# Two-expert routing behind a graph propagation: the second bias of an expert tile rides with its weights, and VectorE adds it

## The chip, the cores and the metric

The kernel runs on one core of a Trainium2 chip. The metric is the device time of one execution in microseconds, and the median of three is 822.98 (822.23 to 824.63). The core has TensorE (PE; PEld is its weight load), VectorE (DVE), ScalarE (ACT), GpSimd (POOL), and SyncE (SP), which here does nothing but issue transfers.

## What is computed

`x` is 4096 rows of 128 features and `adj` a 4096 by 4096 mask. The first half is a graph layer: a softmax over the edges, applied twice to the features. Its result is added to `x`. The second half, which the change touches, is a mixture of 8 experts of which every row takes 2:

```python
logits = xn @ Wr + br
top_vals, top_idx = top_k(logits, 2)
w = softmax(top_vals)
for e in range(8):
    h = gelu(xn @ W1[e] + b1[e])
    y_e = h @ W2[e] + b2[e]
    y = y + y_e * w_full[..., e, None]
```

A row has 128 features, the hidden layer `h` 256. `b2[e]`, 128 numbers for each expert, is the second bias.

## The kernel before, in words

**The two passes.** The graph layer runs over 8 superblocks of 512 columns (`S` = 8), each over 32 row blocks taken in 16 pairs (`p` = 0 to 15). One row block of one superblock is a unit: 32 units to a superblock. For a unit ScalarE (L661) and VectorE (L972) each write a 128 by 512 tile of masks into a ring of four, and TensorE multiplies with them (`sums`, 16 matmuls of 128 columns in the second pass, L1540). The second pass is where the mixture is interleaved: while superblock `s` is summed, the rows of superblock `s-1` are finished, normed and routed by VectorE, in pieces placed by hand after particular pairs.

**The tiles.** Rows of superblocks 0 to 5 are routed: they are scattered by expert to `z_dram` (POOL, L580), and worked on as tiles of 128 rows of one expert. Two superblocks make a group `k` (`PH` = 3 groups), a group has `NT` = 23 tiles, so there are 69. Each goes through these steps, and a round does a different step of three successive tiles:

- SP's `load_tile` (L423) loads 64 KB of rows (L428) and 256 KB of the expert's `W1` and `W2` (L430) into buffer `n % RT`, with `RT` = 6. It waits on `ty_done`, that is for TensorE to be done with the tile six back. `value_load` reads the row and the expert from a table in front of each of the two issues.
- In round `r` TensorE turns tile `r` (`turn_tile`, L1637, two transposes), makes the hidden layer of tile `r-1` (`hidden_tile`, L1647, six matmuls), and the rows of tile `r-2` (`rows_tile`, L1659, two fp32 matmuls of four records in all, and L1662, three matmuls for the bias).
- VectorE copies the turned tile out of PSUM (`turned_tile`, L1360). ScalarE applies the gelu (`gelu_tile`, L754, two instructions), copies the result out of bank 7 (`result_tile`, L775) and issues its store to `y_dram` (`store_tile`, L780).

The bias matmuls of L1662 have only 8 partitions: `owned[k]` holds, for each tile, a column of eight with a one at its expert, and `b2p` is `b2` cut into three bf16 parts. VectorE makes the parts in `route_constants` (L1139 to L1147) and the column in `tile_tables` (L1302).

**What sets the order.** `ROUNDS` fixes after which unit a round stands. Groups 0 and 1 have a round after every second unit, from pair 4 of superblock 3 (group 0) or 5 (group 1) to pair 12 of the next. Group 2 has one after every unit, from pair 4 of superblock 7 to the end. TensorE does round `u` behind unit `u`; ScalarE and VectorE do it behind the masks of unit `u + 4` (`tile_round(... - RING)`). All three run strictly in program order.

**Around it.** `w_dram` holds each expert's packed weights, one run of 2 KB for each of 128 partitions. SP writes it once, early in the second pass (L417 and L419), waits for `pack_out`, then for the tables and the scattered rows (L434 and L435), and begins to load tiles. Results are gathered back by POOL (`gather_rows`, L591, 16 indirect transfers of 64 KB for each group), and VectorE adds them in (`add_routed`, L1374). Superblocks 6 and 7 are worked on densely at the end (L1691, L1706), when no tile is left.

Of the kernel before, what the change touches and what calls it, by code (L numbers as in the profile page):

```python
# [26 lines left out]
P = 128  # L27
N = 4096
F = 128
# [3 lines left out]
S = T // SB  # L33
# [3 lines left out]
E = 8  # L37
H = 256
HH = H // P
# [10 lines left out]
NT = (2 * CAP + E * (P - 1)) // P  # L50
ROWS = E * CAP + 2 * W
RT = 6
# [15 lines left out]
def program(nc, x, adj, h0, a, temp, gamma, beta, Wr, br, W1, b1, W2, b2, out):  # L68
    with ExitStack() as ctx:
# [14 lines left out]
        w_dram = nc.dram_tensor("w_dram", (E, P, 2 * H), F32, kind="Internal").ap()  # L84
# [65 lines left out]
        wtile = [spare[:, 8 + 2 * n:10 + 2 * n, 0:2, :] for n in range(RT)]  # L150
        w1t = [spare16[:, 8 + 2 * n, 0:2, :] for n in range(RT)]
        w2t = [spare[:, 9 + 2 * n, 0:2, :] for n in range(RT)]
        ztile = [spare16[:, 20 + n, 1, :] for n in range(RT)]
        ytile = [spare[:, 20 + n, 0, :] for n in range(RT)]
# [6 lines left out]
        owned = [b[0:E, 112:124].bitcast(BF16) for b in tab]  # L161
# [32 lines left out]
        b2p = [t1[0:E, 0, F:F + 64].bitcast(BF16), t1[0:E, 0, F + 64:2 * F].bitcast(BF16), t1[0:E, 1, F:F + 64].bitcast(BF16)]  # L194
        b2rest = scr[0:E, 8 * NT:8 * NT + F]
# [121 lines left out]
        def _(sp):  # L317
# [103 lines left out]
            sp.wait_ge(pack_out, 48)  # L421

            def load_tile(k, i):  # L423
                n = k * NT + i
                if n >= RT:
                    sp.wait_ge(ty_done, n - RT + 1)
                first_row = sp.value_load(itab[k][0:1, 1, i:i + 1])
                sp.dma_start(ztile[n % RT], z_dram[k % 2][ds(first_row, P), :]).then_inc(tile_in[n % RT], 16)  # L428
                owns = sp.value_load(itab[k][0:1, 0, i:i + 1])
                sp.dma_start(wtile[n % RT], w_dram[ds(owns, 1)].rearrange("o p (j c w) -> (o p) j c w", j=2, c=2)  # L430
                             ).then_inc(tile_in[n % RT], 16)
# [191 lines left out]
        def _(act):  # L623
# [133 lines left out]
            def tile_round(unit):  # L757
                if unit in ROUNDS:
                    k, r = ROUNDS[unit]
                    if 0 <= r - 3:  # L760
                        store_tile(k, r - 3)
                    if 0 <= r - 1 < NT:
                        gelu_tile(k, r - 1)
                    if 0 <= r - 2:
                        result_tile(k, r - 2)
                    if r == NT + 1:
                        store_tile(k, NT - 1)

            def result_tile(k, i):

                n = k * NT + i
                act.wait_ge(ty_done, n + 1)
                if n >= RT:
                    act.wait_ge(y_out[n % RT], n // RT * 16)
                nc.scalar.activation(ytile[n % RT], bank[7][:, 0:F], ACT.Copy).then_inc(ty_ready, 1)  # L775
# [58 lines left out]
        def _(dve):  # L834
# [298 lines left out]
            def route_constants():  # L1133
                dve.wait_ge(zero_out, ZEROS * 16)
                nc.vector.tensor_scalar(first, iota[:], float(CAP), None, ALU.mult)
                nc.vector.tensor_scalar(multiples, iota[:], float(P), None, ALU.mult)
                nc.vector.tensor_tensor(upto, iota[:].unsqueeze(1).to_broadcast([P, E, E]),
                                        iota[:].unsqueeze(2).to_broadcast([P, E, E]), ALU.is_le)
                nc.vector.tensor_copy(b2p[0], b2s[:])  # L1139
                dve.drain()  # L1140
                nc.vector.tensor_tensor(b2rest, b2s[:], b2p[0], ALU.subtract)
                dve.drain()
                nc.vector.tensor_copy(b2p[1], b2rest)
                dve.drain()
                nc.vector.tensor_tensor(b2rest, b2rest, b2p[1], ALU.subtract)
                dve.drain()
                nc.vector.tensor_copy(b2p[2], b2rest)  # L1147
                dve.drain()
# [139 lines left out]
            def tile_tables(k):  # L1288
# [13 lines left out]
                nc.vector.tensor_scalar(owned[k][:, 0:NT], expert[0:E], here[0:E], None, ALU.is_equal)  # L1302
# [59 lines left out]
            def tile_round(unit):  # L1362
                if unit in ROUNDS:
                    k, r = ROUNDS[unit]
                    if r < NT:
                        turned_tile(k, r)

# [134 lines left out]
        def _(pe):  # L1502
# [148 lines left out]
            def rows_tile(k, i):  # L1651
                n = k * NT + i
                pe.wait_ge(th_ready, n * HH + HH)
                if i == 0:
                    pe.wait_ge(tables_ready, k + 1)
                if n:
                    pe.wait_ge(ty_ready, n)
                for c in range(HH):
                    mm = nc.tensor.matmul(bank[7][:, 0:F], htile[n % 2][:, c, :], w2t[n % RT][:, c, :],  # L1659
                                          start=(c == 0), stop=False)  # L1660
                for c in range(3):
                    mm = nc.tensor.matmul(bank[7][:, 0:F], owned[k][:, i:i + 1].to_broadcast([E, P]), b2p[c],  # L1662
                                          start=False, stop=(c == 2))
                mm.then_inc(ty_done, 1)
# [128 lines left out]
```

## Time and profile before

| | |
|---|---|
| median of three executions | 822.98 us |
| the profiled execution, its own time | 826.0 us |
| its span in the trace | 824.3 us |
| mean granted clock of TensorE | 0.989 |
| PE busy | 745.1 us, 90% |
| PEld busy | 706.6 us, 86% |
| DVE busy | 648.2 us, 79% |
| ACT busy | 634.9 us, 77% |
| POOL busy | 239.9 us, 29% |
| bytes moved | 141.41 MB |

The span begins with the first instruction of the trace. The clock is a share of full speed, 2.4 GHz. A matmul's recorded duration contains its way through the array, so successive matmuls overlap in the records, and the cost of one in a row of many is the distance between the starts. An engine's idle time is in square brackets behind an instruction, with what ended it. The trace's windows give, for a stretch, the busy time of each engine, the clock, the share of time in which the 16 DMA engines were busy, and the rate they moved.

### The profile page before, as it was taken

Reading aid. Unit: us, or ns where it says so; the run is one execution under the profiler, and the core shown is the slowest. Engines: PE = TensorE matmul, PEld = TensorE weight load, DVE = VectorE, ACT = ScalarE, POOL = GpSimd, SP = SyncE. Lnnn points to the kernel's source line nnn. Section 1 sums busy time; section 2 is a strip of 40 time slices with the busy share of each in tenths; the row PEclk is TensorE's granted clock in tenths of the full one; section 3 lists DMA queues with packets and bytes.
Section 4 is the critical chain, followed back from the end, with each engine's and each line's share of the span. In section 5 each row is a group of like instructions: output and inputs, shape, how many; then the busy total and the mean of one; then the engine's idle time right before and its main releaser. Section 6 shows DMA issues by size and latency. Waiting matters only on the chain.

```text
span 824.3 us, 31440 instructions
## 1 busy us (share of the span) xinstructions
PE 745.1 (90%) x12471; PEld 706.6 (86%) x12471; DVE 648.2 (79%) x2061; ACT 634.9 (77%) x1114; POOL 239.9 (29%) x379
## 2 busy tenths in 40 slices
PE   3737899999999999999988897999889997998897
PEld 3737799999999999999988897999889997886676
DVE  6659999999999999996869987666777669454445
ACT  4649989999999999997557786787777866764542
POOL 2068020413122221304120532130584107602600
PEclk9999999999999999999899999999999999999999
DMA  8244467788888878776493505462166513863101
GB/s 256 73 155 158 156 199 235 247 246 253 263 257 249 251 256 248 233 219 186 163 362 100 168 18 149 126 191 82 50 185 177 172 52 100 242 182 99 49 14 39
DMA packets 118033, 141.41 MB, mean 172 GB/s; under 512 B 8280, under 2 KB 74880, under 8 KB 117888
## 3 DMA queue, kind: packets, MB, share of 16 engines
q1 hardware_dynamic: 102272, 120.69, 47.5%
q0 software_dynamic: 5680, 14.19, 6.0%
q10 hardware_dynamic: 9936, 4.53, 1.9%
q8 instruction: 100, 1.64, 0.8%
q14 instruction: 45, 0.37, 0.1%
HBM read 112.81 MB, written 26.56 MB: 169 GB/s over the span
## 4 chain that ended last, share of the span: by engine, by line
PE 50%; DVE 23%; ACT 10%; issue 5%; DMA 4%; DVEq 3%; POOL 2%; POOLq 1%; SPq 0%; ACTq 0%
PE bank L1540 30%; DVE ring L972 7%; DVE z L953 4%; PE bank L1659 4%; PE bank L1706 3%; ACT ring L661 3%; PE bank L1691 3%; PE bank L1647 3%; PE bank L1662 2%; ACT hT L652 2%; DVE v L939 1%; ACT hT L653 1%; DVE edges L962 1%; PE bank L1560 1%; PE bank L1510 1%
## 5 line engine op out<-in xcount | busy, mean ns | idle before, releaser
L1540 PE MATMUL bank<-v,ring 128*128 128x128 f16 x8192 | 542.3, 219 | 42.8 <-DVE ring L972 37.3
L1540 PEld LDWEIGHTS bank<-v,ring 128*128 128x128 bf16 x8192 | 487.4, 97 | 54.6 <-issue 21.8
L661 ACT ACTIVATE ring<-edges,kpow 128x512 bf16<-128x512 int8 x512 | 349.5, 717 | 110.5 <-PE bank L1540 87.1
L1546 PE MATMUL bank<-sq,ring 128*128 128x6 bf16 x2048 | 283.5, 168 | 0.0
L972 DVE TENSOR_SCALAR ring<-edges,kpow 128x512 bf16<-128x512 int8 x512 | 235.6, 492 | 58.8 <-PE bank L1540 50.5
L1546 PEld LDWEIGHTS bank<-sq,ring 128*128 128x128 bf16 x2048 | 196.4, 96 | 0.3 <-issue 0.3
L953 DVE TENSOR_SCALAR z<-thr,f 128x512 uint8<-128x512 f32 x256 | 114.0, 487 | 1.0
L580 POOL DMA_INDIRECT z_dram<-edges,wts x48 | 50.3, 1048 | 172.8 <-DVE wts L1266 150.0
L534 POOL TENSOR_SCALAR t<-xs,mant 128x128 f16<-128x128 f32 x24 | 21.3, 899 | 160.9 <-DVE xs L1005 160.9
L962 DVE SCALAR_TENSOR_TENSOR edges<-bank,z 128x256 uint32<-128x256 uint32 x128 | 53.7, 420 | 7.5 <-PE bank L1560 0.2
L591 POOL DMA_INDIRECT edges<-y_dram,edges x48 | 52.1, 1085 | 24.8 <-issue 24.8
L754 ACT ACTIVATE edges<-bank,edges,bound 128x128 f32<-128x128 f32 x138 | 54.7, 446 | 5.9 <-PE bank L1647 5.8
L1659 PE MATMUL bank<-edges 128*128 128x128 f32 x276 | 45.8, 289 | 0.5 <-ACT edges L775 0.5
L652 ACT ACTIVATE hT<-stage 128x1024 uint8<-128x1024 f32 x43 | 45.1, 1050 | 0.0
L653 ACT ACTIVATE hT<-stage 128x1024 uint8<-128x1024 f32 x43 | 45.1, 1049 | 0.0
L1560 PE MATMUL bank<-identb,hT 128*128 128x128 bf16 x512 | 39.7, 221 | 2.6 <-DVE colmean L911 1.7
L1647 PE MATMUL bank<-edges 128*128 128x128 f16 x414 | 34.9, 221 | 3.3 <-ACT edges L754 3.3
L1659 PEld LDWEIGHTS bank<-edges 128*128 128x128 f32 x276 | 36.3, 192 | 0.6 <-ACT edges L754 0.6
L1560 PEld LDWEIGHTS bank<-identb,hT 128*128 128x128 bf16 x512 | 29.8, 98 | 3.0 <-DVE colmean L911 2.0
L1647 PEld LDWEIGHTS bank<-edges 128*128 128x128 f16 x414 | 26.1, 98 | 4.2 <-DVE edges L1360 2.7
L1691 PE MATMUL bank<-z,stage 128*128 128x512 f16 x96 | 25.5, 407 | 2.7 <-ACT nat L741 2.5
L741 ACT ACTIVATE nat<-bank,bcol,bound 128x512 f32<-128x512 f32 x16 | 11.7, 774 | 18.1 <-PE bank L1691 18.1
(275 smaller groups left out, 843.8 us busy)
## 6 DMA issues: line engine op xcount, KB each, us to landing
stage<-in_adj SPq DMA_DIRECT2D x43, 1024.0 KB, 5.6
nat<-in_adj SPq DMA_DIRECT2D x21, 1024.0 KB, 5.5
edges<-w_dram SPq DMA_DIRECT2D x69, 256.0 KB
z_dram<-scr SPq DMA_DIRECT2D x18, 512.0 KB, 8.4
edges<-z_dram SPq DMA_DIRECT2D x69, 64.0 KB
y_dram<-edges ACTq DMA_DIRECT2D x69, 64.0 KB, 2.8
v<-v_dram SPq DMA_DIRECT2D x12, 256.0 KB, 4.1
edges<-in_x SPq DMA_DIRECT2D x4, 512.0 KB, 6.8
```

What stands on the lines that cost most here:

```text
L652: nc.scalar.activation(signs[:, m % 2, 0], by_column(adjc[m % SLOTS][:, 0:2]), ACT.Sign)
L653: nc.scalar.activation(signs[:, m % 2, 1], by_column(adjc[m % SLOTS][:, 2:4]), ACT.Sign).then_inc(gt_done, 1)
L661: nc.scalar.activation(by_tile(ring[:, 0, (2 * p + q) % 4, :]), by_pair(codes8[:, ds((jt + q) * N + s * W, W)]), ACT.Relu, scale=kpow[:, 0 ...
L754: nc.scalar.activation(htile[n % 2][:, c, :], bank[6][:, c * P:(c + 1) * P], ACT.Gelu, bias=btab[k][:, i, c:c + 1], scale=bound[:, 6:7]).t ...
L953: ins = nc.vector.tensor_scalar(level[:, pair % 2, q], thr[:, 1, :], f2[:, 2 * p + q:2 * p + q + 1], float(POS), ALU.is_lt, ALU.mult)
L962: nc.vector.scalar_tensor_tensor(codes32[:, 2 * p:2 * p + 2, s], turned32[m % 2][:, pair % CP * 2:pair % CP * 2 + 2], 7, level32[:, pair % ...
L972: nc.vector.tensor_scalar(by_tile(ring[:, 1, (2 * p + q) % 4, :]), by_pair(codes8[:, ds((jt + q) * N + s * W, W)]), float(NEG), kpow[:, 2, ...
L1540: mm = nc.tensor.matmul(acc[t][:, g * F:(g + 1) * F], lhs, v[:, g, jt + q, k * F:(k + 1) * F], start=lead and g + k == 0 and t % 2 == 0, s ...
L1546: mm = nc.tensor.matmul(squares[:, o:o + 6], lhs, sq[:, jt + q, g, :], start=lead and g == 0 and t == 0, stop=False, skip_group_check=True)
L1560: tr = nc.tensor.transpose(tp[c % 2][:].bitcast(BF16)[:, g * P:(g + 1) * P], twins[:, c % 2, g * P:(g + 1) * P], identb[:])
L1647: mm = nc.tensor.matmul(bank[6][:, c * P:(c + 1) * P], w1t[n % RT][:, a, c * P:(c + 1) * P], zcol[n % 2][:, b * F:(b + 1) * F], start=(a + ...
L1659: mm = nc.tensor.matmul(bank[7][:, 0:F], htile[n % 2][:, c, :], w2t[n % RT][:, c, :], start=(c == 0), stop=False)
```

## The change

`b2` goes into the packed weights: `w_dram` grows from 2 KB to 3 KB a partition and expert, the third KB being `b2[e]` twice, the same in every partition. Two more transfers write it. A tile's load then brings 384 KB of weights and bias in place of 256, as three runs of 1 KB a partition in place of two. The three bias matmuls, the cut into parts, and the `owned` columns go. `result_tile` moves from ScalarE's `tile_round` to VectorE's, after `turned_tile`, and is an addition of bank 7 and the bias tile. The buffers are laid out anew and there are five (`RT` = 5). A load waits on `ty_ready`, which is counted up when the result has been taken out of PSUM.

```diff
-RT = 6
+RT = 5
-        w_dram = nc.dram_tensor("w_dram", (E, P, 2 * H), F32, kind="Internal").ap()
+        w_dram = nc.dram_tensor("w_dram", (E, P, 3 * H), F32, kind="Internal").ap()
...
+        wtile = [spare[:, 8 + 3 * n:11 + 3 * n, 0:2, :] for n in range(RT)]
+        b2tile = [spare[:, 10 + 3 * n, 0, :] for n in range(RT)]
...
-            sp.wait_ge(pack_out, 48)
+            for k in range(2):
+                sp.dma_start(w_dram[:, :, 2 * H + k * F:2 * H + (k + 1) * F],
+                             b2.unsqueeze(1).to_broadcast([E, P, F])).then_inc(pack_out, 16)
+            sp.wait_ge(pack_out, 80)
...
                 if n >= RT:
-                    sp.wait_ge(ty_done, n - RT + 1)
+                    sp.wait_ge(ty_ready, n - RT + 1)
...
-                sp.dma_start(wtile[n % RT], w_dram[ds(owns, 1)].rearrange("o p (j c w) -> (o p) j c w", j=2, c=2)
+                sp.dma_start(wtile[n % RT], w_dram[ds(owns, 1)].rearrange("o p (j c w) -> (o p) j c w", j=3, c=2)
                              ).then_inc(tile_in[n % RT], 16)
...
@@ ScalarE, tile_round
-                    if 0 <= r - 2:
-                        result_tile(k, r - 2)
...
-                nc.scalar.activation(ytile[n % RT], bank[7][:, 0:F], ACT.Copy).then_inc(ty_ready, 1)
...
@@ VectorE, route_constants
-                nc.vector.tensor_copy(b2p[0], b2s[:])
-                dve.drain()
-                nc.vector.tensor_tensor(b2rest, b2s[:], b2p[0], ALU.subtract)
...
@@ VectorE, tile_tables
-                nc.vector.tensor_scalar(owned[k][:, 0:NT], expert[0:E], here[0:E], None, ALU.is_equal)
...
@@ VectorE, tile_round
                     if r < NT:
                         turned_tile(k, r)
+                    if 0 <= r - 2:
+                        result_tile(k, r - 2)
+
+            def result_tile(k, i):
+
+                n = k * NT + i
+                dve.wait_ge(ty_done, n + 1)
+                if n == 0:
+                    dve.wait_ge(pos_ready, (S + 3) * 2 * PAIRS)
+                if n >= RT:
+                    dve.wait_ge(y_out[n % RT], n // RT * 16)
+                nc.vector.tensor_tensor(ytile[n % RT], bank[7][:, 0:F], b2tile[n % RT], ALU.add).then_inc(ty_ready, 1)
...
@@ TensorE, rows_tile
-                if i == 0:
-                    pe.wait_ge(tables_ready, k + 1)
                 if n:
                     pe.wait_ge(ty_ready, n)
                 for c in range(HH):
                     mm = nc.tensor.matmul(bank[7][:, 0:F], htile[n % 2][:, c, :], w2t[n % RT][:, c, :],
-                                          start=(c == 0), stop=False)
-                for c in range(3):
-                    mm = nc.tensor.matmul(bank[7][:, 0:F], owned[k][:, i:i + 1].to_broadcast([E, P]), b2p[c],
-                                          start=False, stop=(c == 2))
+                                          start=(c == 0), stop=(c == HH - 1))
                 mm.then_inc(ty_done, 1)
```

## Rows read from the trace of the kernel before

**Rows 1.** Windows: us, busy of each engine (instructions), clock, DMA share, GB/s.

```profile
605.00:651.00 46.00, 44.84 (x671) 41.56 (x668) 33.17 (x121) 35.25 (x79) 21.86 (x23) 1.00 0.64 181
...
620.00:628.00 8.00, 8.00 (x129) 7.55 (x128) 6.79 (x30) 5.78 (x14) 0.00 (x0) 1.00 0.63 175
...
704.00:712.00 8.00, 8.00 (x106) 7.10 (x105) 2.31 (x6) 5.67 (x15) 6.17 (x7) 0.99 0.82 230
712.00:720.00 8.00, 7.84 (x112) 6.99 (x110) 5.19 (x16) 5.09 (x15) 4.26 (x6) 1.00 0.95 264
...
730.00:740.00 10.00, 10.00 (x146) 9.07 (x145) 4.43 (x17) 6.84 (x18) 0.00 (x0) 1.00 0.62 169
```

**Rows 2.** Timeline (start, us, what), all engines: one round of group 2.

```profile
737.22 0.34 SPq L428 DMA_DIRECT2D edges<-z_dram  x1
...
737.59 0.28 PE L1637 MATMUL bank<-t,edges 128*128 128x128 f16 x2
...
737.70 0.50 PE L1647 MATMUL bank<-edges 128*128 128x128 f16 x6
...
738.02 0.55 SPq L430 DMA_DIRECT2D edges<-w_dram  x1
738.03 0.66 PE L1659 MATMUL bank<-edges 128*128 128x128 f32 x4
738.19 0.28 DVE L1360 COPY edges<-bank 128x256 f16<-128x256 f16 x1
...
738.63 0.34 PE L1662 MATMUL bank<-t,edges 8*128 8x128 bf16 x3
...
738.90 1.07 PE L1540 MATMUL bank<-v,ring 128*128 128x128 f16 x16
739.10 0.27 ACT L775 ACTIVATE edges<-bank 128x128 f32<-128x128 f32 x1
739.43 0.34 SPq L428 DMA_DIRECT2D edges<-z_dram  x1
```

**Rows 3.** Timeline of narrow stretches of that round: single matmuls.

```profile
738.42 0.27 PE L1659 MATMUL bank<-edges 128*128 128x128 f32 x1
...
738.75 0.21 PE L1662 MATMUL bank<-t,edges 8*128 8x128 bf16 x1
```

**Rows 4.** Groups by line and form, 497 to 765 us: busy, mean ns, idle before.

```profile
L1662 PE MATMUL bank<-t,edges 8*128 8x128 bf16 x207 | 23.2, 218 | 0.0
...
L1010 DVE SCALAR_TENSOR_TENSOR t<-bank,cc,t 128x128 f32<-128x128 f32 x24 | 6.7, 338 | 3.8 <-ACT t L682 3.8
```

**Rows 5.** Timeline, DVE and PE: the parts of the bias being made, and TensorE after.

```profile
450.54 0.21 DVE L1139 CAST t<-b2s 8x128 bf16<-8x128 f32 x1
...
452.11 0.24 DVE L1242 TENSOR_SCALAR loc<-small 128x4 f32<-128x4 f32 x2
...
453.13 1.95 PE L1540 MATMUL bank<-v,ring 128*128 128x128 f16 x32 [1.09 <-DVE ring L972]
...
456.14 14.47 PE L1540 MATMUL bank<-v,ring 128*128 128x128 f16 x256 [1.07 <-DVE ring L972]
```

**Rows 6.** Waits of SP's queue: total us, times, longest.

```profile
SPq L426 <- DMA z_dram<-edges,wts: 59.1, 2, 30.2
```

**Rows 7.** Timeline, SP and PE: the first tile loads of group 2.

```profile
693.49 0.34 SPq L428 DMA_DIRECT2D edges<-z_dram  x1
694.31 0.56 SPq L430 DMA_DIRECT2D edges<-w_dram  x1
695.36 0.35 SPq L428 DMA_DIRECT2D edges<-z_dram  x1
...
697.66 0.28 PE L1637 MATMUL bank<-t,edges 128*128 128x128 f16 x2 [0.64 <-DMA edges<-w_dram]
```

**Rows 8.** Timeline, POOL, SP and PE: the tenth load of group 2 and its tile.

```profile
712.38 1.66 POOL L600 DMA_DIRECT2D out_x<-edges  x2
...
713.05 1.70 SPq L430 DMA_DIRECT2D edges<-w_dram  x1
...
720.91 0.28 PE L1637 MATMUL bank<-t,edges 128*128 128x128 f16 x2 [1.06 <-DMA edges<-w_dram]
```

More of the change, by code:

```diff
@@ L149, in program @@
         zrows = [spare16[:, SB:2 * SB, s, :] for s in range(ROUTED)]
[L150 to L154, printed above, removed]
+        wtile = [spare[:, 8 + 3 * n:11 + 3 * n, 0:2, :] for n in range(RT)]
+        w1t = [spare16[:, 8 + 3 * n, 0:2, :] for n in range(RT)]
+        w2t = [spare[:, 9 + 3 * n, 0:2, :] for n in range(RT)]
+        b2tile = [spare[:, 10 + 3 * n, 0, :] for n in range(RT)]
+        ztile = [spare16[:, 23 + n // 2, n % 2, :] for n in range(RT)]
+        ytile = [spare[:, 24 + n, 2, :] for n in range(RT)]
         zcol = [spare16[:, 26 + n, 0, :] for n in range(2)]
@@ L160, in program @@
         ytab = [b[:, 96:112].bitcast(U32).rearrange("p (h k t) -> p h k t", h=2, k=2) for b in tab]
-        owned = [b[0:E, 112:124].bitcast(BF16) for b in tab]
         btab = [b[:, 2 * NT:4 * NT].rearrange("p (n k) -> p n k", k=HH) for b in tab]
@@ L193, in program @@
         here = t1[:, 3, F + 24:F + 25]
-        b2p = [t1[0:E, 0, F:F + 64].bitcast(BF16), t1[0:E, 0, F + 64:2 * F].bitcast(BF16), t1[0:E, 1, F:F + 64].bitcast(BF16)]
-        b2rest = scr[0:E, 8 * NT:8 * NT + F]
         identh = t1[:, 3, F + 32:F + 96].bitcast(F16)
@@ L763, in tile_round @@
                         gelu_tile(k, r - 1)
-                    if 0 <= r - 2:
-                        result_tile(k, r - 2)
                     if r == NT + 1:
                         store_tile(k, NT - 1)
[L769 to L774, printed above, removed]
-                nc.scalar.activation(ytile[n % RT], bank[7][:, 0:F], ACT.Copy).then_inc(ty_ready, 1)
             def store_tile(k, i):
@@ L1138, in route_constants @@
                                         iota[:].unsqueeze(2).to_broadcast([P, E, E]), ALU.is_le)
-                nc.vector.tensor_copy(b2p[0], b2s[:])
-                dve.drain()
-                nc.vector.tensor_tensor(b2rest, b2s[:], b2p[0], ALU.subtract)
[L1142 to L1147, printed above, removed]
                 dve.drain()
```

## The prediction

> **What bounds the kernel now.** I read the windows first. While tiles are worked on, TensorE has next to no idle time: 44.84 busy of 46.00 us in a stretch of group 1, 10.00 of 10.00 in one of group 2, at the full clock, with VectorE busy 33.17 of 46.00 and 4.43 of 10.00 [rows 1]. So what leaves TensorE's stream there shortens the kernel, until something else comes late. Second, the timeline of one round of group 2, for what TensorE spends and who follows whom. A round and its unit take 2.21 us, the distance of two loads of SP (737.22 to 739.43) [rows 2]. Third, the starts of SP's loads against the turning of the tile they bring, because the change adds bytes and takes away a buffer: there are two places to look, the group's first tile and a wait in the middle [rows 7, 8].
>
> **Bias matmuls, removed.** The recorded 218 ns of each [rows 4] is its way through the array. What it costs is the distance of starts: from 738.63, the first of the three, to 738.90, the next unit's first matmul: 0.27 us a tile [rows 2]. 46 tiles of groups 0 and 1 at 0.27 are 12.4 us, 23 of group 2 are 6.2, together 18.6. Bounds of the 0.27: single matmuls show that the last of the three starts at 738.75, so 0.15 of the 0.27 lies behind it, and 0.21 lies between the last fp32 matmul (738.42) and the first of the three, where the four fp32 starts from 738.03 to 738.42 are 0.13 apart [rows 2, 3]. If the 0.15 is something that stays, less about 0.06 for a matmul, the saving is 0.18; if both gaps belong to the matmuls of 8 rows, it is 0.27 + 0.08 = 0.35. I take 0.27. The Trainium skill (TensorEngine Tiling, on its rules for tile modes) says that a change of tiling mode drains TensorE; going in and out of 8-row matmuls would be such a change, and by that rule the saving would be the 0.35, or 24 us in all. The trace has the two gaps but cannot say whose they are.
>
> **VectorE's preparation, removed.** The cut of the bias into parts takes VectorE from 450.54 to 452.11, 1.57 us, in a stretch in which TensorE then waits for VectorE's masks 1.09 and 1.07 us [rows 5]. That is on the path: 1.5 us gained (between 0, if other work moves into the way, and 1.6). The column of ones, three times, is nearest to the 0.21 us cast on 8 partitions [rows 5]: 0 to 0.6 in all, taken as 0.3. Together 1.8 us.
>
> **The table wait of TensorE and the two packing transfers.** The table wait goes for nothing, as SP waits for the same tables before any tile can be there. The two transfers (1,024 runs of 512 B each) lie in front of SP's wait for the scattered rows, which is 59.1 us in two waits, the longest 30.2 [rows 6]. They are covered by it. Without that cover they would cost like other transfers of this size, several us once.
>
> **The copy, from ScalarE to VectorE.** ScalarE loses 0.27 us a tile [rows 2], which was beside TensorE's work: nothing. VectorE gains one instruction on 128x128 out of PSUM, between 0.28 (its copy, L1360 [rows 2]) and 0.34 us (L1010, with three inputs [rows 4]); I take 0.3. It also gains a wait: for TensorE to end the whole round, about 0.8 us after the transposes that VectorE waits for today. Behind it in VectorE's order are the pieces of routing and the masks of the next unit. The masks are four units ahead, and unit u + 5's cannot begin before TensorE ends unit u + 1, so in itself the wait is free. (The wait for the store five tiles back comes four rounds after that store's issue, and ScalarE had the like of it.) It costs where VectorE is full. In 620 to 628 us it is busy 6.79 of 8.00 [rows 1]; 2.6 rounds at 0.3 make that 7.6, in the 7.3 us that TensorE would need after the change. So in such stretches (five pairs of a superblock, two superblocks fully and two in part) the saving is lost: three and a half times five at 0.27 is at most 4.7 us, at least 0; the masks ahead in the ring pay for part of it. I take 1.5.
>
> **The load, 384 KB in place of 256, one buffer less, released later.** Count from the turning of tile n to that of tile n + 5, which is now the next in the same buffer. Tile n's rows are done in round n + 2. In that round, from the transposes (737.59) to the end of the last matmul (738.63 + 0.34) it is 1.38 us, 1.11 without the bias. Then the addition, 0.3. Then 0.46 from release to SP's first issue (738.97 to 739.43), 0.80 from that to the weights' issue (737.22 to 738.02) [rows 2], and from there the landing: 3.35 us for the group's first tile (694.31 to 697.66) [rows 7]. More bytes: the issue takes 0.34 us for 128 runs and 0.55 for 256 [rows 2], so 0.2 more for 384; and 131 KB more at 264 GB/s for a DMA share of 0.95, so 278 GB/s when full [rows 1], are 0.47. Landing 4.0, and the sum 6.7 us in which three rounds must fit. The Trainium skill (DMA: Bandwidth & Descriptors, on the anatomy of a transfer) gives 436 GB/s for the variable part; by that figure the bytes cost 0.3 and the sum is 6.5. This case's windows never show such a rate.
>
> In a round of 2.21 us the tile work is 1.31 (737.59 to 738.90 [rows 2]), so a unit by itself takes 0.90. Groups 0 and 1 have two units to a round: 3.11 us now, 2.84 after; three are 8.5, and the 6.7 fits with 1.8 to spare. It does not fit when the transfers bunch: the share of 0.64 [rows 1] grows with 131 KB in 2.84 us (46 GB/s more) and a pace 9% quicker to some 0.87. I take 1 us lost (0 to 4).
>
> Group 2 would have rounds of 1.94 us: three are 5.8, less than 6.7. So the load becomes the pace: 6.7 / 3 = 2.23 us a round, what it is today. This is what is late next. From tile 5 to tile 22 there are 18 such rounds. The first four fall where the gathers run: 230 GB/s and a share of 0.82 [rows 1], and 59 GB/s more is 289, above the 278 that a full share moves; I take 2.5 us each. The next four fall where stores and loads of POOL pile in: there one landing takes 7.86 us today (713.05 to 720.91) and TensorE loses 1.06 us with the lead of six buffers [rows 8]. With that landing three rounds take 2.67 + 7.86 = 10.5, 3.5 each. The remaining ten at 2.23. Sum 10.0 + 14.0 + 22.3 = 46.3, against 18 x 2.21 + 1.06 = 40.8 today: 5.5 lost. The other seven rounds save 0.27 each, 1.9, and the first tile lands 0.5 later. With part of the bunching absorbed by the five tiles loaded ahead at the start (SP issues one in 1.87 us, 693.49 to 695.36 [rows 7]) I take 3.0 us slower for group 2 (6 faster, if nothing of this binds, to 20 slower).
>
> **Sum.** -12.4 - 1.8 + 1.5 + 1.0 + 3.0 = -8.7 us. Against the profiled execution, whose time is 826.0 at a span of 824.3: 817.3. That execution is 3.0 above the median of 822.98; for the median 814.3.
>
> **Rivals.**
> 1. Everything stays covered and TensorE keeps the pace in all groups: -18.6 - 1.8, so 802.6. For: idle of TensorE is nearly nil today, and a landing in a quiet stretch is not seen, only that it is under the lead. Against: 1.06 us lost with six buffers [rows 8].
> 2. VectorE is the bound in the full stretches of all four superblocks, with its wait in front of the routing pieces: the upper bound of that term, 4.7 in place of 1.5, so 817.5. For: 6.79 of 8.00 busy. Against: 33.17 of 46.00 over the superblock [rows 1].
> 3. **Slower.** The landing of the weights, in group 2. If all 18 gated rounds see the 7.86 us of [rows 8], they take 3.5 us each: 63.0 against 40.8, less 1.4 for the others: +20.8, and the sum is -12.4 - 1.8 + 1.5 + 1.0 + 20.8 = +9.1, so 832.1. The point from which it is slower than before is a round of (40.8 + 1.4 + 11.7) / 18 = 3.0 us, a mean landing of 6.3 us. For: the DMA share is already 0.95 there, and the change adds 59 GB/s. Against: 0.62 in the quiet stretch [rows 1], and first landings of 3.35 [rows 7].
> 4. The same mechanism at a landing near 6.3, and no change that can be told: about 823.
>
> That the change doesn't do what it says is hardly possible: the matmuls go from the program. Its wait on `pos_ready` is for masks that are behind it by then.
>
> **How the numbers follow.** Forecast (809 to 819) 0.50; rival 1 (800 to 808) 0.18; rival 2 0.10; rival 3 0.14; rival 4 0.08. The time is the forecast's 814.3. The range leaves out the lower part of rival 1 and most of rival 3: 804 to 823. A measurement of this kernel tells about 0.3% from no change, 2.5 us: faster than that are the forecast and rivals 1 and 2, 0.78; same 0.08; slower 0.14.
>
> **What would show each step.** In the profile after: no L1662, and the first matmul of a unit 0.13 to 0.21 us after the last fp32 matmul's start. A pair with its round takes 2.84 us in groups 0 and 1. In group 2 SP's weight issues are 2.2 us apart late and up to 3.5 in the middle, with TensorE's transposes waiting for `w_dram` in most rounds, some 10 us in total; VectorE's addition takes 0.28 to 0.34 us. The stretch around 450 us is 1.5 us shorter. The prediction is wrong if group 2's rounds are at 1.94 us (rival 1), above 3.0 (rival 3), or if TensorE waits in groups 0 and 1 for more than 5 us in all.

## The result, and the profile after

The changed kernel takes 818.88 us (median of nine, 815.0 to 821.13) against 822.98 (820.38 to 824.63) in the same sittings. The ratio is 0.9948, 95% interval 0.9932 to 0.9965: 4.3 us faster. Forecast were 814.3 us and a range of 804 to 823. The sign and the range held; the gain is half of the one forecast.

The chain of work that ended last, in shares of the span, for the kernel before; then the busy line and the same chain for the one after:

```profile
PE 50%; DVE 23%; ACT 10%; issue 5%; DMA 4%; DVEq 3%; POOL 2%; POOLq 1%; SPq 0%; ACTq 0%
```

```profile
PE 726.0 (89%) x12264; PEld 699.9 (86%) x12264; DVE 663.1 (81%) x2122; ACT 624.1 (76%) x1045; POOL 240.0 (29%) x379
...
PE 44%; DVE 20%; DMA 10%; ACT 9%; issue 7%; DVEq 3%; POOL 3%; SPq 2%; POOLq 2%; ACTq 0%
```

TensorE's share of the chain fell by 6 points and that of transfers rose by 6. Who waited for whom, from 440 to 770 us after, says which transfers:

```profile
PEld bank L1630 <- DMA edges<-w_dram: 22.7, 18, 3.3
...
PE bank L1630 <- DMA edges<-w_dram: 19.5, 17, 3.2
```

TensorE now waits 19.5 us, at 17 tiles, for the load of weights; in the kernel before it was 1.9. The same round as in [rows 2], near the same place of group 2 (SP and DVE from the timelines of those engines):

```profile
737.21 0.35 SPq L429 DMA_DIRECT2D edges<-z_dram  x1
737.24 0.28 PE L1630 MATMUL bank<-t,edges 128*128 128x128 f16 x2
...
737.70 0.66 PE L1650 MATMUL bank<-edges 128*128 128x128 f32 x4
...
738.06 0.55 SPq L431 DMA_DIRECT2D edges<-w_dram  x1
...
738.40 0.29 DVE L1359 TENSOR_TENSOR edges<-bank,edges 128x128 f32<-128x128 f32 x1 [0.37 <-PE bank L1650]
...
739.49 0.35 SPq L429 DMA_DIRECT2D edges<-z_dram  x1
```

```profile
738.20 0.50 PE L1533 MATMUL bank<-v,ring 128*128 128x128 f16 x6
```

From the first fp32 matmul (737.70) to the next unit's first (738.20) it is 0.50 us; before it was 738.03 to 738.90, 0.87 [rows 2]. So a tile costs TensorE 0.37 us less, not 0.27. The 384 KB issue still takes 0.55 us. The windows of group 2 (columns as in [rows 1]):

```profile
694.00:704.00 10.00, 8.18 (x117) 7.62 (x117) 5.28 (x14) 6.03 (x14) 8.78 (x10) 1.00 0.92 252
704.00:712.00 8.00, 4.03 (x58) 3.67 (x57) 4.35 (x14) 3.06 (x7) 0.08 (x1) 0.99 0.99 319
712.00:720.00 8.00, 8.00 (x70) 7.93 (x69) 3.69 (x23) 3.05 (x7) 0.00 (x0) 0.58 0.36 117
...
730.00:740.00 10.00, 8.75 (x126) 7.97 (x124) 6.19 (x20) 5.89 (x12) 0.00 (x0) 1.00 0.79 218
```

In 704 to 712 the DMA engines are full and TensorE is idle half of the time. In the next 8 us it is busy throughout, yet does only 70 matmuls, at a mean granted clock of 0.58: most of that window runs at 1.2 of 2.4 GHz. Single lines of TensorE say the same: a wait of 2.15 us, then a unit of 16 matmuls recorded as 1.87 us, where [rows 2] has 1.07. The third line is a wait late in the group.

```profile
711.23 0.28 PE L1630 MATMUL bank<-t,edges 128*128 128x128 f16 x2 [2.15 <-DMA edges<-w_dram]
...
714.00 1.87 PE L1533 MATMUL bank<-v,ring 128*128 128x128 f16 x16
...
742.83 0.28 PE L1630 MATMUL bank<-t,edges 128*128 128x128 f16 x2 [1.39 <-DMA edges<-w_dram]
```

**Where the time went, by stretch.** A group is measured from the start of the transposes of its tile 0 to those of its tile 22. For group 2 after they are:

```profile
684.98 0.29 PE L1630 MATMUL bank<-t,edges 128*128 128x128 f16 x2
...
745.24 0.28 PE L1630 MATMUL bank<-t,edges 128*128 128x128 f16 x2 [0.39 <-DMA edges<-w_dram]
```

The same two starts, read in every kernel's profile, give this table (us). "256, 5, DVE" is a load of 256 KB, five buffers, the result taken by VectorE; the two rows of other bias matmuls keep 256 KB, six buffers and ScalarE.

| kernel | group 0 | group 1 | group 2 | median | ratio to before (95%) |
|---|---|---|---|---|---|
| before (256, 6, ACT) | 71.62 | 72.41 | 53.22 | 822.98 | 1 |
| after (384, 5, DVE) | 65.19 | 70.13 | 60.26 | 818.88 | 0.9948 (0.9932 to 0.9965) |
| e1 no bias (256, 6, ACT) | 64.50 | 65.40 | 47.06 | 802.33 | 0.9756 (0.9735 to 0.9778) |
| e2 no bias (256, 5, ACT) | 64.57 | 65.29 | 55.15 | 805.77 | 0.9791 (0.9771 to 0.9810) |
| e3 (256, 5, DVE) | 63.98 | 66.36 | 56.53 | 809.41 | 0.9830 (0.9807 to 0.9853) |
| e4 (384, 6, DVE) | 63.49 | 66.38 | 54.23 | 811.31 | 0.9866 (0.9847 to 0.9885) |
| e5 bias 128 rows deep | 68.15 | 68.53 | 51.33 | 810.65 | 0.9844 (0.9811 to 0.9878) |
| e6 one bias matmul | 65.21 | 66.47 | 47.85 | 802.71 | 0.9766 (0.9734 to 0.9798) |
| e7 (256, 6, DVE) | 63.96 | 66.32 | 47.91 | 802.68 | 0.9768 (0.9735 to 0.9801) |
| e8 before with 5 buffers | 71.82 | 72.31 | 55.21 | 827.39 | 1.0059 (1.0035 to 1.0083) |
| e11 after, store later | 65.02 | 67.93 | 58.76 | 815.90 | 0.9921 (0.9891 to 0.9950) |

After against before: group 0 -6.4, group 1 -2.3, group 2 +7.0. The two profiled spans differ by 6.9 us, more than the medians; 2.5 of that is there before the second pass comes to anything changed. The same wait of TensorE, in the kernel before and after:

```profile
424.89 1.95 PE L1540 MATMUL bank<-v,ring 128*128 128x128 f16 x32 [0.91 <-DVE ring L972]
```

```profile
422.37 1.95 PE L1533 MATMUL bank<-v,ring 128*128 128x128 f16 x32 [0.34 <-DVE ring L963]
```

Without those 2.5 the profiles differ by 4.4, near the 4.1 of the medians.

Each row's three groups come from one execution, and that is not always a typical one of its kernel. The profiled executions took 800.05 us in e1, 806.6 in e4 and 799.53 in e7, 2 to 5 us below their medians; in e2 it was 806.05. e11's group 1 is 2.2 us shorter than the changed kernel's, though its edit touches nothing there. So a difference of 2 us in one group shows nothing by itself.

**The clock over all tiles.** While tiles are worked on, the changed kernel's clock falls in three places besides 712 to 720:

```profile
504.00:512.00 8.00, 7.91 (x106) 7.75 (x105) 4.50 (x13) 6.07 (x10) 0.00 (x0) 0.81 0.65 194
640.00:648.00 8.00, 7.82 (x97) 7.59 (x94) 5.51 (x24) 6.75 (x11) 0.00 (x0) 0.79 0.35 103
688.00:696.00 8.00, 7.51 (x94) 7.32 (x95) 4.83 (x17) 6.92 (x13) 6.17 (x7) 0.79 0.80 234
```

In the kernel before it falls in one:

```profile
698.00:706.00 8.00, 6.10 (x72) 5.49 (x70) 4.72 (x22) 5.17 (x10) 6.12 (x6) 0.79 0.79 216
```

The first two stand right behind TensorE's waits of 3.16 and 2.76 us for a load, which end at 502.89 and 639.55. With the 0.58 of 712 to 720, (1 - clock) x 8 over all four windows is 8.2 us, against 1.7 in the kernel before.

### The profile page after: what moved, and what is told of

Same layout as the page of the kernel before. It is cut to its first block, busy times and chain, and to the rows that moved or that the text cites. A ratio compares the mean times of both kernels' runs of the same rounds, so it can differ in the third digit from the quotient of the medians.

```text
span 817.4 us, 31017 instructions
## 1 busy us (share of the span) xinstructions
PE 726.0 (89%) x12264; PEld 699.9 (86%) x12264; DVE 663.1 (81%) x2122; ACT 624.1 (76%) x1045; POOL 240.0 (29%) x379
## 4 chain that ended last, share of the span: by engine, by line
PE 44%; DVE 20%; DMA 10%; ACT 9%; issue 7%; DVEq 3%; POOL 3%; SPq 2%; POOLq 2%; ACTq 0%
PE bank L1533 26%; DMA edges<-w_dram 7%; DVE ring L963 6%; DVE z L944 4%; PE bank L1694 3%; PE bank L1650 3%; ACT ring L662 3%; PE bank L1679 3%; PE bank L1640 2%; ACT hT L653 2%; DVE v L930 1%; ACT hT L654 1%; DVE edges L953 1%; PE bank L1553 1%; PE bank L1503 1%
## 5 line engine op out<-in xcount | busy, mean ns | idle before, releaser
L1533 PEld LDWEIGHTS bank<-v,ring 128*128 128x128 bf16 x8192 | 495.8, 98 | 47.0 <-issue 25.8
L1630 PE MATMUL bank<-t,edges 128*128 128x128 f16 x138 | 19.7, 226 | 21.3 <-DMA edges<-w_dram 19.5
L1359 DVE TENSOR_TENSOR edges<-bank,edges 128x128 f32<-128x128 f32 x69 | 19.9, 289 | 21.1 <-PE bank L1650 20.5
L1630 PEld LDWEIGHTS bank<-t,edges 128*128 128x128 f16 x138 | 9.9, 100 | 25.1 <-DMA edges<-w_dram 22.7
```

The costliest lines, as they stand in the source:

```text
L1533: mm = nc.tensor.matmul(acc[t][:, g * F:(g + 1) * F], lhs, v[:, g, jt + q, k * F:(k + 1) * F], start=lead and g + k == 0 and t % 2 == 0, s ...
```

## Experiments

The theory after the result: the removal pays more than was forecast, and the load of the weights takes most of it back. The load differs in three things at once (bytes, buffers, the moment of release), and the addition on VectorE is the rival. Every difference of medians below carries an uncertainty of 2 to 4 us, as the intervals of the table say.

### The bias matmuls gone, and nothing else (e1), and with five buffers (e2)

```diff
-                                          start=(c == 0), stop=False)
-                for c in range(3):
-                    mm = nc.tensor.matmul(bank[7][:, 0:F], owned[k][:, i:i + 1].to_broadcast([E, P]), b2p[c],
-                                          start=False, stop=(c == 2))
+                                          start=(c == 0), stop=(c == HH - 1))
```

e2 has, besides, `RT = 5`.

> The kernel before without the three bias matmuls of a tile (the second bias of the routed rows is left out); six buffers, 256 KB loads and ScalarE's copy stay. Theory drain (entering and leaving 8-row matmuls costs as much as the matmuls): a round is 0.375 us shorter, as in the changed kernel's rounds that wait for nothing (3.11 to 2.73), so 69 x 0.375 = 26 us, less a few for loads: about 799. Theory issue distance (0.27 a tile, as predicted): 804. If the loads of 256 KB with six buffers cannot follow either, group 2 stays at 2.2 us a round and it is above 806.

> The same with five buffers in place of six, release still by TensorE's end of the tile. Theory lead (the time from release to need is too short with five): group 2 falls back from 1.84 to about 2.2 us a round and this is 6 to 9 us slower than with six. Theory bytes (the 128 KB more are what is late): within 2 us of the kernel with six buffers.

Measured: 802.33 and 805.77 us. TensorE's timeline of a round of group 2 in e1:

```profile
721.85 0.27 PE L1637 MATMUL bank<-t,edges 128*128 128x128 f16 x2
...
722.30 0.66 PE L1659 MATMUL bank<-edges 128*128 128x128 f32 x4
722.80 1.06 PE L1540 MATMUL bank<-v,ring 128*128 128x128 f16 x16
723.69 0.27 PE L1637 MATMUL bank<-t,edges 128*128 128x128 f16 x2
```

A round takes 1.84 us (721.85 to 723.69) against 2.21, and 2.73 against 3.11 in groups 0 and 1. That is the drain theory's figure. The total came out 20 us shorter, between the two theories' sums. Six buffers of 256 KB follow even this pace: 1.1 us of waits for weights.

Five buffers in place of six cost 8.1 us in group 2 (47.06 to 55.15) and nothing in groups 0 and 1. The windows of the full stretch, first e1, then e2:

```profile
694.47:702.47 8.00, 6.84 (x99) 6.51 (x96) 5.36 (x19) 5.01 (x13) 3.93 (x5) 1.00 0.98 300
702.47:710.47 8.00, 7.22 (x107) 6.99 (x107) 5.52 (x29) 6.31 (x16) 0.00 (x0) 1.00 0.78 246
```

```profile
692.92:700.92 8.00, 5.22 (x77) 4.68 (x76) 4.59 (x13) 4.73 (x12) 3.77 (x5) 1.00 1.00 297
700.92:708.92 8.00, 8.00 (x72) 7.94 (x70) 2.96 (x21) 3.13 (x8) 0.00 (x0) 0.57 0.45 142
```

With six buffers TensorE idles 1.2 us in the full stretch and keeps its clock. With five it idles 2.8, and in the next 8 us the mean clock is 0.57: 3.4 us of them are lost to the clock alone ((1 - 0.57) x 8). The waits for weights grew by only 4.7 us; the clock is most of the rest. In total e2 is 3.4 us above e1, less than the 6 to 9 expected by the lead theory but beyond the 2 of bytes. The two profiled executions are 6.0 apart. e2's has the lowest mean clock of its five (0.985; the others have 0.989 to 0.991), so most executions of e2 seem to lose less to the clock than the one shown.

### The changed kernel with 256 KB (e3), with six buffers (e4), with both (e7)

e3 loads only the weights, and VectorE adds `colmean` in the place of the bias. The second bias is left out and another vector added; the work is the same.

```diff
-                sp.dma_start(wtile[n % RT], w_dram[ds(owns, 1)].rearrange("o p (j c w) -> (o p) j c w", j=3, c=2)
+                sp.dma_start(wtile[n % RT][:, 0:2],
+                             w_dram[ds(owns, 1), :, 0:2 * H].rearrange("o p (j c w) -> (o p) j c w", j=2, c=2)
```

e4 keeps 384 KB and finds room for a sixth buffer in two arrays that lie idle while tiles are worked on:

```diff
-RT = 5
+RT = 6
-        ztile = [spare16[:, 23 + n // 2, n % 2, :] for n in range(RT)]
-        ytile = [spare[:, 24 + n, 2, :] for n in range(RT)]
+        ztile = [hT1[:].bitcast(F16)[:, n * 2 * F:(n + 1) * 2 * F] for n in range(RT)]
+        ytile = [nat[:, n * F:(n + 1) * F] for n in range(RT)]
...
+            for n in range(RT):
+                act.wait_ge(y_out[n], 16 * len([g for g in range(ALLT) if g % RT == n]))
```

The last wait stands before ScalarE's first gelu of the dense part, which writes into `nat`. e7 has both edits, and so leaves out the bias as e3 does.

> The changed kernel with 256 KB loads as before; VectorE adds another vector of 128 in the place of the bias (the second bias of the routed rows is left out, a wrong one added). Five buffers, release by VectorE and the moved addition stay. Theory bytes: nearly all of the waits for weights (19.5 us in the changed kernel) go, about 803. Theory lead: most of them stay, about 812. Theory VectorE (the moved addition is what costs): above 814 with few waits for weights.

> The changed kernel with six buffers: the rows and results of a tile move to space that is free while tiles are worked on. 384 KB loads and VectorE's addition stay. Theory lead: waits for weights fall from 19.5 us to a few, about 806. Theory bytes: they stay above 12 us, and the time above 813.

> The changed kernel with six buffers and 256 KB loads; VectorE adds another vector in the place of the bias (the second bias of the routed rows is left out, a wrong one added). Against the kernel without bias matmuls (802.3) only the addition on VectorE and the release by VectorE differ. Theory VectorE costs little: within 2 us, 801 to 804. Theory VectorE costs what the kernel with five buffers and 256 KB lost beyond the one with five buffers and ScalarE (3.6 us): 805 to 807. Against the changed kernel with six buffers (811.3) it is the 128 KB alone.

Measured: 809.41, 811.31 and 802.68 us. With the changed kernel's 818.88 they make a square:

| | 384 KB | 256 KB |
|---|---|---|
| five buffers | 818.88 | 809.41 |
| six buffers | 811.31 | 802.68 |

The sixth buffer is worth 7.6 us at 384 KB and 6.7 at 256; the bytes cost 9.5 us with five buffers and 8.6 with six. Neither of the two theories of e3 and e4 has it alone: they add, within the intervals, to 16.2 us (14.8 by the ratios, 0.9948 less 0.9768). e3 and e4 each fell between the numbers expected by the two. The windows of e4, then of e7:

```profile
694.00:704.00 10.00, 5.24 (x64) 4.88 (x64) 4.58 (x16) 3.86 (x8) 2.15 (x3) 0.93 1.04 342
704.00:712.00 8.00, 8.00 (x82) 7.93 (x83) 4.32 (x26) 3.05 (x8) 0.00 (x0) 0.66 0.38 116
```

```profile
694.00:704.00 10.00, 8.21 (x118) 7.86 (x116) 7.90 (x38) 5.87 (x13) 3.30 (x5) 1.00 0.96 301
704.00:712.00 8.00, 7.63 (x114) 7.42 (x114) 6.44 (x27) 6.07 (x14) 0.00 (x0) 1.00 0.71 207
```

The bytes alone, with six buffers, do what the missing buffer does: 4.8 us idle while the DMA engines are full, then the low clock. This execution took 806.6 us at a mean clock of 0.989; the four of e4 that took 810.8 to 812.4 have 0.981 to 0.985. So part of the price of the bytes is paid in clock, in stretches that this profile does not show.

e7 also bounds the rival. VectorE takes the result and releases the buffer in it, and it takes 802.68 us against 802.33 of e1, ratios 0.9768 and 0.9756 with intervals that overlap. But e7 lacks VectorE's preparation too, which e1 still has. From one and the same wait of TensorE ahead of it to one behind it in e1 and in e7:

```profile
445.51 1.95 PE L1540 MATMUL bank<-v,ring 128*128 128x128 f16 x32 [0.22 <-DVE ring L972]
...
493.47 6.70 PE L1540 MATMUL bank<-v,ring 128*128 128x128 f16 x88 [2.14 <-DVE ring L972]
```

```profile
445.98 1.95 PE L1536 MATMUL bank<-v,ring 128*128 128x128 f16 x32 [0.20 <-DVE ring L966]
...
491.56 8.10 PE L1536 MATMUL bank<-v,ring 128*128 128x128 f16 x128 [1.85 <-DVE ring L966]
```

That is 47.96 us in e1 and 45.58 in e7: e7 has 2.4 us in hand from there, and the medians are equal. So the move to VectorE may cost some 3 us, with an uncertainty as large; neither 0 nor the 1.5 of the forecast nor the 4.7 of its rival is excluded. It cannot be what parts the changed kernel from e7, which has the same addition: those 16 us are the load. With five buffers e3 less e2 is 3.6 us, and e3 lacks the same preparation. There the release comes later by the addition, and the lead is already short; how much of it is that was not measured.

### Five buffers in the kernel before (e8 and again e10)

`RT = 5` in the kernel before, and nothing else.

> The kernel before with five buffers and nothing else. Its rounds in group 2 are 2.21 us, so the lead is two and a half rounds longer in time than after the bias matmuls are gone. Theory lead (only the quick rounds run into it): 0 to 2 us slower, 822 to 825. Theory that five buffers cost the same at any pace: 3.4 us slower, as without the bias matmuls, 826 or more.

> The kernel before with five buffers once more, beside e9 on one chip: its loss of 4.9 us was larger than its waits for weights in the one profile (2.9 us, against 1.9 with six). Theory lead: 4 to 6 us slower than before again. Theory chance: within 2 us of before.

Measured: 827.39 us at a ratio of 1.0059 (1.0035 to 1.0083), and 827.5 at 1.0077 (1.0053 to 1.0100). Five buffers in place of six cost 5 to 6 us even at the old pace of 2.21 us a round. The theory that a slower round gives the lead back falls. Where the 5 us lie the two profiles do not say. In both profiled executions TensorE waited 2.9 us for weights, against 1.9 with six buffers, group 2 took 55.21 and 54.54 us against 53.22, and the clock did not fall behind the full stretch. But these two executions took 824.92 and 824.14 us, below the median of their kernel, while the profiled one of the kernel before took 826.0, above its own. The mean clocks of all executions say more. In e8 and e10 together, the seven that took 830 us or more have 0.983 to 0.985, the six that took under 825.5 have 0.989 to 0.993. A clock lower by 0.006 over 825 us is 5 us, the size of the loss. So the cost of the missing buffer at this pace goes with lost clock. In which stretch it is lost was not seen; that it is the full one, as in e2, is likely and not shown.

### The depth of the bias matmuls (e5), and one in place of three (e6)

e5 makes `b2s`, the parts and `owned` 128 partitions deep, with zeros from row 8 up:

```diff
-        owned = [b[0:E, 112:124].bitcast(BF16) for b in tab]
+        owned = [b[:, 112:124].bitcast(BF16) for b in tab]
...
-                    mm = nc.tensor.matmul(bank[7][:, 0:F], owned[k][:, i:i + 1].to_broadcast([E, P]), b2p[c],
+                    mm = nc.tensor.matmul(bank[7][:, 0:F], owned[k][:, i:i + 1].to_broadcast([P, P]), b2p[c],
```

e6 loads `b2` at rows 0, 32 and 64, lays the three parts there in one tile, and has ones at the expert's row in each of the three places:

```diff
+                nc.vector.tensor_copy(b2all, b2p[0])
+                dve.drain()
+                nc.vector.tensor_copy(b2all[32:64], b2p[1][32:64])
+                nc.vector.tensor_copy(b2all[64:96], b2p[2][64:96])
...
-                nc.vector.tensor_scalar(owned[k][:, 0:NT], expert[0:E], here[0:E], None, ALU.is_equal)
+                nc.vector.tensor_scalar(owned[k][:, 0:NT], expert, row32, None, ALU.is_equal)
...
-                for c in range(3):
-                    mm = nc.tensor.matmul(bank[7][:, 0:F], owned[k][:, i:i + 1].to_broadcast([E, P]), b2p[c],
-                                          start=False, stop=(c == 2))
+                mm = nc.tensor.matmul(bank[7][:, 0:F], owned[k][:, i:i + 1].to_broadcast([P, P]), b2all,
+                                      start=False, stop=True)
```

> The kernel before with its three bias matmuls made 128 rows deep (the rows from 8 up hold zeros); nothing else of a tile is changed. Theory drain (it is the change between 8-row and 128-row matmuls that costs): three matmuls at the spacing of their neighbours, 0.056 us each, so 0.17 in place of 0.375 a tile, rounds of 2.90 in place of 3.11 us, and 69 x 0.205 = 14 us less, about 808 to 810. Theory issue (each bias matmul costs its slot whatever its depth): no change, 822.

> The three parts of the bias laid at rows 0, 32 and 64 of one 128-row tile, the column of ones with three ones, and one bias matmul a tile in place of three; six buffers, 256 KB loads and ScalarE's copy as before. Theory drain: 0.056 us a tile remains of 0.375, rounds of 2.79 us, 22 us gained less a quarter of a us for VectorE's two extra copies; with the loads unchanged about 804 to 806, which beats every version with the bias in the load. Theory issue: one third of 0.375 remains, 0.125 a tile, 808 to 810.

Measured: 810.65 and 802.71 us. TensorE's timeline in e5, then in e6:

```profile
721.18 0.28 PE L1638 MATMUL bank<-t,edges 128*128 128x128 f16 x2
...
721.62 0.66 PE L1660 MATMUL bank<-edges 128*128 128x128 f32 x4
722.12 0.33 PE L1663 MATMUL bank<-t,edges 128*128 128x128 bf16 x3
722.29 1.06 PE L1541 MATMUL bank<-v,ring 128*128 128x128 f16 x16
723.18 0.28 PE L1638 MATMUL bank<-t,edges 128*128 128x128 f16 x2
```

```profile
722.33 0.66 PE L1673 MATMUL bank<-edges 128*128 128x128 f32 x4
722.83 0.22 PE L1675 MATMUL bank<-t,edges 128*128 128x128 bf16 x1
722.88 1.06 PE L1554 MATMUL bank<-v,ring 128*128 128x128 f16 x16
```

In e5 the four fp32 matmuls take 0.50 us to the next start (0.60 in [rows 2]) and the three bias matmuls 0.17 (0.27 there): the same three matmuls, sixteen times deeper, cost 0.20 us less. The round is 2.00 us (721.18 to 723.18). So of the 0.37 us, 0.17 were the matmuls and 0.20 the passage into 8 rows and out again, 0.10 on each side. Inside the three the spacing was already that of their neighbours: 738.63 to 738.75 for two steps, 0.06 each [rows 2, 3]. The median fell by 12 us where 0.20 a tile makes 14. e6 leaves one matmul at 0.05. It is below the 804 to 806 expected. It gains 20 us on the kernel before and 16 on the changed one, with the loads, buffers and engines of the kernel before. This is the version to keep.

### Eight buffers for it (e9)

e6 with `RT = 8`, the rows and results placed as in e4.

> The kernel with one bias matmul of 128 rows (e6, 802.7 us) and eight buffers of 256 KB in place of six, rows and results in space that is free while tiles are worked on. Its waits for weights were 3.5 us. Theory lead: with two more tiles ahead these go, and it is 2 to 3 us faster than e6, about 800. Theory supply (the waits left are for the first tile of a group and for what the DMA engines can move, not for the lead): within 1.5 us of e6.

Measured: 802.53 us, ratio 0.9765 (0.9740 to 0.9791). TensorE's waits for weights fell from 3.5 us to 0.9, as the lead theory has it, but the time is e6's, as the supply theory has it. The intervals, 2 to 3 us either way, leave room for both. No gain of more than six buffers is shown at 256 KB.

### The burst in the middle of group 2 (e11 and e12)

The full stretch is where POOL issues five transfers of 256 KB in a row; [rows 8] has the first two, and in the changed kernel they are

```profile
700.22 1.63 POOL L601 DMA_DIRECT2D out_x<-edges  x2
701.83 0.77 POOL L568 DMA_DIRECT2D xs<-in_x  x1
702.57 0.77 POOL L569 DMA_DIRECT2D nat<-in_L_gnn_h  x1
703.31 0.77 POOL L570 DMA_DIRECT2D nat<-feat_dram  x1
```

The first two, group 0's finished rows, can wait:

```diff
                     gather_rows(1)
-                    store_routed(0)
+            store_routed(0)
             store_routed(1)
```

e11 is the changed kernel with this edit, e12 is e6 with it.

> The changed kernel with one step moved: POOL's store of group 0's finished rows (two transfers of 256 KB, which stand directly before three loads of 256 KB in the middle of group 2) comes after those loads and waits, at the end of superblock 7, beside the next store. Five buffers, 384 KB loads and VectorE's addition stay. Theory burst and clock (TensorE idles for weights while five transfers pile up, and its clock then falls to 1.2 GHz for some 7 us): the share of 1.01 and the idle 4 of 8 us in that stretch shrink, no window there shows a clock under 0.9, and the time falls by 3 to 6 us, to 813 to 816. Theory steady lead (the waits are spread over group 2 and the burst is one among many): within 2 us of the changed kernel, 817 to 820.

> The kernel with one bias matmul of 128 rows (e6) and the same step moved. Theory burst and clock: e6 has only 1 us idle in that stretch and no fall of the clock, so 1 to 2 us at most, 801 to 802. Theory steady lead: no change, 802 to 803.

Measured: 815.90 us at 0.9921 (0.9891 to 0.9950), and 802.07 at 0.9751 (0.9721 to 0.9781). The windows of e11:

```profile
698.19:706.19 8.00, 4.49 (x65) 4.13 (x65) 4.61 (x15) 3.06 (x6) 3.26 (x5) 1.00 0.96 304
706.19:714.19 8.00, 6.36 (x90) 6.03 (x88) 4.23 (x26) 4.12 (x9) 0.00 (x0) 1.00 0.70 220
```

The fall of the clock is gone, as expected, though the idle time of the full stretch is hardly less (3.5 us of 8, with one wait of 2.88 us for a load). The 3.0 us are at the low end of what was expected, and the interval overlaps the changed kernel's, so the gain is likely and not shown. Nor is it only the burst: this execution of e11 has the full clock in groups 0 and 1 too, which the edit doesn't touch, and the changed kernel's profiled one has not. The nine executions of the changed kernel lie from 815.0 us at a mean clock of 0.994 to 821.13 at 0.983; how often the clock falls differs from one to the next. TensorE's waits for weights are 16.4 us at 20 tiles, more tiles than before the edit: so the steady lack of lead seems the larger part of the loss, the burst with its clock the smaller. For e12 nothing can be told from e6.

## Why the prediction was right in kind and wrong in size

**In short.** The change gained 4.1 to 4.3 us where 8.7 were forecast. The mechanism was right in the main. What failed is the size of the term of the load: it cost 10.2 us in the sum, and the square measured 16.2 (14.8 by the ratios). One part of it, the clock that falls behind TensorE's waits, was put at nothing without a reason. The matmuls' saving was too small as well, 0.27 us a tile for 0.37, and hid part of the miss. The prediction also named a sign of its being wrong, over 5 us of waits for weights in groups 0 and 1. There were 6.9: 3.16, 0.41, 0.54 and 2.76 at four tiles.

**Bias matmuls: the step "what it costs is the distance of starts: 0.27 us a tile" was too small.** It measured 0.37 (0.87 to 0.50). The working had the right bound, 0.35, "if both gaps belong to the matmuls of 8 rows", and chose the lower figure. e5 shows that they do. The rule quoted there from the Trainium skill (TensorEngine Tiling (Array Packing), Key Properties: a change drains TensorE) was the right one to follow: the trace agrees with a cost of 0.10 us on each side, though what TensorE does in that time no run shows. Its 24 us compare with 20.3 by which e1's three groups are shorter (7.1 + 7.0 + 6.2) and 2.3 more between them, where each group's last rounds lie. The same three groups and gaps are of profiled executions; by the medians e1 gained 20.1.

**VectorE's preparation: right.** It was forecast at 1.8 us, 1.5 of them at once. From the common wait at 424.89 and 422.37 to the next long run of matmuls, TensorE gains 1.1 us; from the last wait ahead of the preparation it is 1.4. Over the whole preparation, up to some 495 us, it is the 2.4 by which e7 is ahead of e1, somewhat more than forecast. [rows 5] has 456.14; after it is

```profile
452.53 14.47 PE L1533 MATMUL bank<-v,ring 128*128 128x128 f16 x256 [0.90 <-DVE ring L963]
```

**The copy on VectorE: 1.5 us forecast, not refuted.** The addition takes 0.29 us, as forecast. e7 and e1 take the same time, but e7 has the 2.4 us of the preparation in hand, so its cost lies somewhere between 0 and 6 us.

**The load: the step "I take 3.0 us slower for group 2" was mis-sized, and so was "I take 1 us lost" for the others.** The mechanism, five buffers with a later release, 128 KB more, a pace set by the landing, is what the square shows. By the prediction's terms the loads cost 10.2: the 6.2 saved in group 2 that they take back, the 3.0 beyond it, and 1.0 elsewhere. The parts of the cycle were right: 1.12 us from transposes to the end of the last matmul (737.24 to 737.70 + 0.66), 0.33 to the end of the addition (738.69), 0.85 between SP's two issues, and 0.47 from a release to the next issue in the round before (0.80 in this one, 738.69 to 739.49). The 0.2 us more for issuing 384 KB did not come. The landing was longer all the same. Of the last seven tiles for which TensorE waited, the weights landed 3.88 to 4.91 us after their issue, 4.40 in the mean, where 4.0 was taken; for instance 738.06 to 742.83, 4.77. With 1.12 + 0.33 + 0.47 + 0.85 + 4.40 = 7.2 in three rounds a round is 2.39; measured from 725.57 to 745.24 eight rounds took 2.46 each, forecast were 2.23. That is 2.3 us over ten rounds.

The prediction split group 2's gated rounds by stretches, and that split can be read off the starts of the transposes. The first four took 12.1 us where it had 10.0, the next four 13.7 (14.0), the last ten 24.4 (22.3): 50.3 against its 46.3. For the kernel before it took the 18 rounds at 40.8; they were 42.8. So 7.5 us were lost there against 5.5 worked out. The step from that down to 3.0 for the group, for the tiles loaded ahead, is the one that nothing in the runs bears out: group 2 was 7.0 slower.

**The clock was not in the sum.** With the time idle in the full stretch TensorE's clock fell to 1.2 GHz, and the next windows lost (1 - 0.58) x 8 = 3.4 us. That is an estimate, and an upper one where TensorE would have waited again. The prediction priced a wait at its own length. Over all tiles the profiled execution lost 8.2 us in this way, against 1.7 before; 1.5 of the difference fell in group 0 and 1.7 in group 1. In group 2 the landing and the clock together are 5.7 us, against 4.0 by which group 2 came out above its forecast (+7.0 to +3.0); the greater saving of TensorE (0.10 us in 23 rounds) pays for the rest.

**Groups 0 and 1: "the 6.7 fits with 1.8 to spare".** It does for most tiles, but in group 1 one tile waited 2.76 us while POOL's loads went through, and the clock behind it (0.79 in 640 to 648) took up to 1.7 more. The group gained 2.3 us where e3 and e4, with fewer bytes or one buffer more, gained 6 and kept the clock there. Group 0's first tile waited 3.16 us: its load is behind the scattered rows, which a faster TensorE does not bring sooner.

**The rivals.** The third, the landing as the pace of group 2, was the right mechanism at a third of its price (rounds of 1.8 to 4.4 us, 2.8 in the mean, in place of 3.5 throughout). The first, everything covered, is e7 and nearly e1: 802.7 and 802.3 us, where its sum said 802.6. It came out by luck: a saving too small, and costs that its sum leaves out. The second, VectorE, has a sum of 817.5, the nearest of all to the measured 818.9, and this too is luck: its price for VectorE is within what e7 leaves open, but the load, which it takes as forecast, is what the square shows to be larger. The forecast's own range held by the same cancelling of too small a saving and too small a loss.

## What to carry to other kernels

Before a small matmul is moved to another engine or into a transfer, look at the starts around it: here half its cost was the passage between 8-row and 128-row matmuls, and filling the rows with zeros took that away. When buffers are cut, write down the cycle from one use of a buffer to the next with the landing as it is under the new load, not as the quiet stretch shows it; one buffer and half again as many bytes cost 15 to 16 us here and added up. And a stall of TensorE is dearer than its length when the clock falls behind it. One profile can mislead about that: compare the mean clocks of all executions before reading a difference of a few us off two of them.

## What the runs showed of the hardware

- Three matmuls of 8 rows between neighbours of 128 cost 0.37 us (before against after and e1); the same three at 128 rows cost 0.17 (e5).
- The issue of 384 KB in 384 runs of 1 KB took 0.55 us, the same as 256 KB in 256 runs. The issue time did not grow with the transfer, though 128 runs take 0.34.
- After 4.0 us idle in a window of 8 (or 2.8 in e2, 4.8 of 10 in e4) the mean granted clock of the next 8 us was 0.57 to 0.66. After 1.2 us idle (e1, e7's 1.8 of 10) it stayed at full speed; but e11 kept it with 3.5 us idle, 2.88 of them in one wait. So the idle time of a window alone does not tell it, and what decides was not looked for.
- 16 DMA engines with a share of 0.99 to 1.04 moved 297 to 342 GB/s (e2, e4, after); the 278 GB/s that the prediction took as their limit, from a window of the kernel before, was too low.
- Executions of one kernel differ in mean granted clock, and the time goes with it: e4 took 805.3 and 806.6 us at 0.989, 810.8 to 812.4 at 0.981 to 0.985.
